# Sums a GpSimd step later, gate steps and weight pieces dealt over more units

### What does this kernel compute?

```python
x = x + 0.5 * L0_ffn(layernorm(x))     # phase 0, "F0"
x = x + L0_attn(layernorm(x))          # phase 1, "A0": 16 heads of 64, window 64
x = x + 0.5 * L0_ffn(layernorm(x))     # phase 2, "F0"
x = x + 0.5 * L1_ffn(layernorm(x))     # phase 3, "F1": 64 experts of width 64
x = x + L1_attn(layernorm(x))          # phase 4, "A1"
x = x + 0.5 * L1_ffn(layernorm(x))     # phase 5, "F1"

def L0_ffn(flat):                      # D = 128, 8 experts of width 512, top 2
    probs = softmax(flat @ router_w.T)
    combine = top2_weights_scattered(probs)          # T x 8
    out = sum over e of mlp(flat, w_fc[e], w_proj[e]) * combine[:, e:e+1]
    return out + mlp(flat, shared_fc, shared_proj)
def mlp(x, fc, proj): return square(relu(x @ fc.T)) @ proj.T
```

### Which lines change?

GpSimd adds group k at unit 2k + 8 instead of 2k + 7 (the last group stays at 2k + 7), and after the unit's rounding instead of before it. What follows the last sum (turning it back, x_add, the next norm and router) stands one unit later behind an F0 item: BEHIND_F0 is 2, and in A0 the steps for it are 2 and 7 instead of 1 and 6. The first item's 20 gate steps stand in units 0 to 5 instead of 0 to 4, TensorE turns the gates at unit 7 instead of 5, and its first router product stands behind the first up product instead of before it. A W0 piece's hi part comes one unit earlier; lo parts stand two units behind their hi part in every phase, as they did in F1 alone. VectorE takes xtlo and the first lo piece before the router's parts. The gate steps between two F0 items stand in units 11 to 17 instead of 11 to 15. ScalarE gets one wait on the last sum before it writes chunk 5 of q and k in A0.

```diff
@@ -180,9 +180,9 @@
         return placed
 
 
-A0 = Attention("A0", 2, DH0, 3, 9, 6, [
+A0 = Attention("A0", 2, DH0, 3, 9, 7, [
     (0, "QK", 4, 0), (1, "QK", 5, 0), (2, "QK", 6, 0), (3, "QK", 7, 0), (7, "V", 2, 0), (8, "V", 3, 0),
-    (9, "QK", 0, 1), (10, "QK", 1, 1), (12, "QK", 2, 1), (13, "QK", 3, 1), (14, "V", 0, 1), (15, "V", 1, 1)], add_step=1)
+    (9, "QK", 0, 1), (10, "QK", 1, 1), (12, "QK", 2, 1), (13, "QK", 3, 1), (14, "V", 0, 1), (15, "V", 1, 1)], add_step=2)
 A1 = Attention("A1", 4, DH1, 2, 10, 6, [
     (0, "QK", 2, 0), (3, "QK", 3, 0), (8, "QK", 0, 1), (9, "V", 0, 1), (12, "QK", 1, 1), (15, "V", 1, 1)],
     early=(10, 12, 13, 14), add_step=2)
@@ -202,9 +202,10 @@
 RSTD, TURN_XN, XT_HI = {"F0": LAG + 1, "F1": LAG}, {"F0": LAG + 4, "F1": LAG + 3}, {"F0": LAG + 4, "F1": LAG + 3}
 ROUTE = {"F0": LAG + 6, "F1": LAG + 5}
 
-BEHIND_F0 = 1
-START_GATES = {0: (1, 2, 3, 4), 1: (5, 6, 7, 8, 9), 2: (10, 11, 12, 13), 3: (14, 15, 16, 17), 4: (18, 19, 20)}
-TURN_GATES = {"F0": 0, "F1": 0, "A": 1, "start": 5}
+BEHIND_F0 = 2
+START_GATES = {0: (1, 2, 3), 1: (4, 5, 6, 7), 2: (8, 9, 10, 11), 3: (12, 13, 14), 4: (15, 16, 17), 5: (18, 19, 20)}
+TURN_GATES = {"F0": 0, "F1": 0, "A": 1, "start": 7}
+SUMMED = {2 * k + LAG + (3 if k < GROUPS - 1 else 2): k for k in range(1, GROUPS)}
 GATED = {2 * k + LAG + 2: k for k in range(GROUPS)}
 SPREAD = {4 * q + LAG + 2: q for q in range(PAIRS)}
 SPREAD_COPY = {4 * q + LAG + 3: q for q in range(PAIRS)}
@@ -215,7 +216,7 @@
 
 GATE_ACT = {("F0", "F0"): 12, ("F0", "F1"): 12, ("F1", "F1"): 11, ("A0", "F0"): 18, ("A1", "F1"): 17}
 GATE_DVE = {
-    ("F0", "F0"): {11: (1, 2), 12: (3, 4, 5, 6, 7, 8, 9, 10), 13: (11, 12, 13, 14), 14: (15, 16, 17), 15: (18, 19, 20)},
+    ("F0", "F0"): {11: (1, 2, 3), 12: (4, 5, 6), 13: (7, 8, 9), 14: (10, 11, 12), 15: (13, 14), 16: (15, 16, 17), 17: (18, 19, 20)},
     ("F0", "F1"): {11: (1, 2), 12: (3, 4), 13: (5, 6, 7, 8), 14: (9, 10, 11), 15: (12, 13, 14)},
     ("F1", "F1"): {11: (1, 2, 3), 12: (4, 5, 6, 7), 13: (8, 9, 10, 11), 14: (12, 13, 14)},
     ("A0", "F0"): {17: (1, 2), 18: (3, 4, 5), 19: (6, 7, 8, 9, 10), 20: (11, 12, 13, 14), 21: (15, 16, 17, 18, 19, 20)},
@@ -241,24 +242,21 @@
     return c - BEHIND_F0 if is_ffn(prv) and PHASES[prv[0]] == "F0" else c
 
 
-def gated_group(ph, it, c):
-
-    if PHASES[ph] == "F0" and c in GATED:
-        return ph, it, GATED[c]
+def of_unit(table, ph, it, c):
+
+    if PHASES[ph] == "F0" and c in table:
+        return ph, it, table[c]
     prv = preceding(ph, it)
-    if is_ffn(prv) and PHASES[prv[0]] == "F0" and c + NU0 in GATED:
-        return *prv, GATED[c + NU0]
+    if is_ffn(prv) and PHASES[prv[0]] == "F0" and c + NU0 in table:
+        return *prv, table[c + NU0]
     return None
 
 
-def pair_spread(ph, it, c):
-
-    if PHASES[ph] == "F0" and c in SPREAD_COPY:
-        return ph, it, SPREAD_COPY[c]
-    prv = preceding(ph, it)
-    if is_ffn(prv) and PHASES[prv[0]] == "F0" and c + NU0 in SPREAD_COPY:
-        return *prv, SPREAD_COPY[c + NU0]
-    return None
+def spread_step(table, ph, it, c):
+
+    if (ph, it) == (0, 0) and c in (LAG + 2, LAG + 3, LAG + 4):
+        return of_unit(table, ph, it, c - 1)
+    return of_unit(table, ph, it, c)
 
 
 def late(u, lag, ph, it):
@@ -546,7 +544,7 @@
             return t[:].rearrange("p c k -> p (c k)")
 
 
-        P0 = add_pieces(w0_in, flat(w0hi), flat(w0lo), NC0 * 256, lambda n: (0, 0, -1 if n < STAGES else CPP * n // 2 - 4))
+        P0 = add_pieces(w0_in, flat(w0hi), flat(w0lo), NC0 * 256, lambda n: (0, 0, -1 if n < STAGES else CPP * n // 2 - 5))
         PA0 = add_pieces(wqkv_in, wqkv_hi[:], wqkv_lo[:], 3 * HEADS * DH0, lambda n: (0, 1, 3 + 3 * n))
         P1 = add_pieces(w1_in, flat(w1hi), flat(w1lo), NC1 * 256, lambda n: (2, (3 + 3 * n) // NU0, (3 + 3 * n) % NU0))
         PA1 = add_pieces(wa1_in, wa1_hi[:], wa1_lo[:], 1024 + P, lambda n: (3, 0, 8 + 4 * n))
@@ -653,9 +651,6 @@
                 nxt = following(ph, it)
                 for c in range(UNITS[PHASES[ph]]):
                     pieces_hi(ph, it, c)
-                    group = gated_group(ph, it, c)
-                    if group and group[2]:
-                        sum_of_group(*group)
                     if c == 6 and (ph, it) == (3, 0):
 
                         pool.wait_ge(down_done.sem, down_done.at(ph, it, 0))
@@ -667,8 +662,11 @@
                             if name == "QK":
                                 parts_of(ph + 1, 0, i)
                     parts_of_unit(ph, it, c)
+                    group = of_unit(SUMMED, ph, it, c)
+                    if group:
+                        sum_of_group(*group)
                 if PHASES[ph] == "F0" and not is_ffn(nxt):
-                    for k in (6, 7, 8):
+                    for k in (k for c, k in SUMMED.items() if c >= NU0):
                         sum_of_group(ph, it, k)
 
             def attention_item(ph, it):
@@ -858,6 +856,9 @@
                         if it:
 
                             act.wait_ge(scores.sem, scores.at(ph, it - 1, 2 * i + 2))
+                        elif i == 5:
+
+                            act.wait_ge(acc_summed.sem, acc_summed.at(ph, 0, 0))
                         nc.scalar.activation(qk0[:, i, :, :].rearrange("p w n -> p (w n)"), b[:],
                                              ACT.Copy).then_inc(qk_ready.sem, 1)
                     else:
@@ -931,7 +932,7 @@
         def _(dve):
             def pieces_lo(ph, it, step):
 
-                for i in piece_at.get((ph, it, step - (2 if PHASES[ph] == "F1" else 0)), ()):
+                for i in piece_at.get((ph, it, step - 2 if step >= 2 else -2), ()):
                     piece_lo(i)
 
             def piece_lo(i):
@@ -1138,10 +1139,10 @@
                 prv, nxt = preceding(ph, it), following(ph, it)
                 if c == Y_UNITS[PHASES[ph]][-1] + 1 and prv and not is_ffn(prv):
                     y_of(prv[0], ATTENTION[PHASES[prv[0]]], 1)
-                pair = pair_spread(ph, it, c)
+                pair = spread_step(SPREAD_COPY, ph, it, c)
                 if pair:
                     spread_copy(*pair)
-                group = gated_group(ph, it, c)
+                group = of_unit(GATED, ph, it, c)
                 if group:
                     gated_of(*group)
                 if (ph, it) == (0, 0):
@@ -1287,6 +1288,8 @@
             for step in range(3):
                 stats_of(0, 0, step)
             xn_of(0, 0)
+            xt_lo_of(0, 0, MISC)
+            piece_lo(0)
             dve.wait_ge(dma_ident, 16)
             dve.wait_ge(dma_router, 16)
             for split, cols in ((router0, slice(0, E0)), (router1, slice(E0, E0 + E1))):
@@ -1295,9 +1298,7 @@
             for split, cols in ((router0, slice(0, E0)), (router1, slice(E0, E0 + E1))):
                 nc.vector.tensor_tensor(split[:, 1, :], router[:, cols], split[:, 0, :].bitcast(F32),
                                         ALU.subtract).then_inc(router_split, 1)
-            xt_lo_of(0, 0, MISC)
-
-            for i in range(STAGES):
+            for i in range(1, STAGES):
                 piece_lo(i)
             for ph, kind in enumerate(PHASES):
                 for it in range(BATCHES):
@@ -1356,11 +1357,9 @@
 
             def spread_at(ph, it, c):
 
-                if PHASES[ph] == "F0" and c in SPREAD:
-                    spread(ph, it, SPREAD[c])
-                prv = preceding(ph, it)
-                if is_ffn(prv) and PHASES[prv[0]] == "F0" and c + NU0 in SPREAD:
-                    spread(*prv, SPREAD[c + NU0])
+                pair = spread_step(SPREAD, ph, it, c)
+                if pair:
+                    spread(*pair)
 
             def turn_cw(ph, it):
 
@@ -1520,6 +1519,9 @@
                         pe.wait_ge(w_lo, P0[0] + (2 * c + 1) // CPP + 1)
                     if ph == 0 or it or c >= len(A_UPS["A0"]):
                         up_of_tokens(ph, it, c)
+                    if (ph, it, c) == (0, 0, 0):
+                        pe.wait_ge(router_split, 4)
+                        route(0, 0)
                     last_y(ph, it, c)
                     if c == turn_gates_at(ph, it):
                         turn_cw(ph, it)
@@ -1745,8 +1747,6 @@
 
             pe.wait_ge(dma_ident, 16)
             turn_xn(0, 0, MISC)
-            pe.wait_ge(router_split, 4)
-            route(0, 0)
             for ph, kind in enumerate(PHASES):
                 for it in range(BATCHES):
                     if kind == "F0":
```

### What does the profiler show before the change?

The page is one execution under the profiler, slowest core; times in us unless marked ns, Lnnn a source line. Parts: engine busy times, 40 slices in busy tenths (PEclk is TensorE's granted clock), DMA queues, the critical chain, the costliest instruction groups (busy, mean ns, idle before and its releaser), DMA issues.

```text
span 438.9 us, 8611 instructions; the slowest of 8 cores (436.1 to 438.9 us)
## 1 busy us (share of the span) xinstructions
PE 374.5 (85%) x2844; PEld 324.8 (74%) x2844; DVE 312.5 (71%) x938; ACT 281.1 (64%) x660; POOL 204.7 (47%) x309
## 2 busy tenths in 40 slices
PE   2658788798999989868797798799979999888997
PEld 1658677796777768767697688789956666788896
DVE  3797977765655575888688697784587875677843
ACT  2637564646777556747476566767678967566773
POOL 2456566563444343645654335315466742044053
PEclk9969898989999999988896899999979998999999
DMA  7637202200000001211210010000000000000000
GB/s 185 164 106 198 67 6 68 58 15 1 1 2 0 2 2 34 76 36 38 74 54 1 0 26 1 2 1 0 1 1 1 3 0 1 1 2 1 13 1 12
DMA packets 7889, 13.85 MB, mean 32 GB/s; under 512 B 1325, under 2 KB 4142, under 8 KB 7846
## 3 DMA queue, kind: packets, MB, share of 16 engines
q1 hardware_dynamic: 7846, 13.31, 11.0%
HBM read 13.04 MB, written 0.26 MB: 30 GB/s over the span
## 4 chain that ended last, share of the span: by engine, by line
PE 39%; DVE 16%; issue 15%; POOL 6%; ACT 3%; DVEq 0%; POOLq 0%; ACTq 0%
PE bank L1315 8%; PE bank L1316 7%; PE bank L1317 7%; PE bank L1682 4%; POOL hhi L647 3%; DVE h_f L1194 3%; PE bank L1705 3%; DVE hlo L1133 3%; PE bank L1552 2%; PE bank L1671 2%; PE bank L1648 2%; DVE masked L1223 2%; PE bank L1673 2%; DVE xn L965 2%; POOL probs L700 1%
## 5 line engine op out<-in xcount | busy, mean ns | idle before, releaser
L753 ACT ACTIVATE r_f<-bank 128x512 f32<-128x512 f32 (+1 forms) x140 | 82.0, 586 | 45.7 <-PE bank L1317 44.7
L1133 DVE TENSOR_TENSOR hlo<-h_f,hhi 128x512 fp32r<-128x512 f32 (+1 forms) x108 | 81.9, 758 | 17.0 <-POOL hhi L647 14.9
L700 POOL TENSOR_SCALAR probs<-probs,rsums 128x128 f32<-128x128 f32 (+1 forms) x128 | 50.9, 411 | 47.5 <-DVE rsums L1237 47.2
L1194 DVE TENSOR_TENSOR h_f<-bank,r_f 128x512 f32<-128x512 f32 x64 | 43.9, 689 | 34.4 <-PE bank L1552 32.2
L848 ACT ACTIVATE probs<-masked,negmax 128x128 f32<-128x128 f32 (+1 forms) x128 | 53.5, 421 | 20.1 <-DVE negmax L1223 19.7
L650 POOL TENSOR_TENSOR hlo<-h_f,hhi 128x512 fp32r<-128x512 f32 x32 | 41.9, 1313 | 49.9 <-ACT hhi L769 49.9
L769 ACT ACTIVATE hhi<-h_f 128x512 fp32r<-128x512 f32 (+1 forms) x68 | 42.0, 618 | 36.1 <-DVE h_f L1194 35.0
L647 POOL TENSOR_SCALAR hhi<-h_f 128x512 fp32r<-128x512 f32 x72 | 51.7, 728 | 22.1 <-ACT h_f L761 22.1
L1315 PE MATMUL bank<-hhi,w0hi 128*128 128x256 f32 x144 | 47.2, 327 | 14.6 <-DVE gated L1117 12.8
L635 POOL TENSOR_TENSOR acc_sb<-acc_sb,gated 128x256 f32<-128x256 f32 x32 | 29.5, 921 | 61.7 <-DVE gated L1117 61.7
L1223 DVE CUSTOM_DVE_ANT_0 masked<-bank,consts 128x128 f32<-128x128 f32 (+1 forms) x128 | 36.0, 319 | 29.9 <-PE bank L1673 29.4
(11 more groups left out here) (161 smaller groups left out, 1044.6 us busy)
## 6 DMA issues: line engine op xcount, KB each, us to landing
stage<-in_w SPq DMA_DIRECT2D x23, 384.0 KB, 3.2
stage<-in_wqkv SPq DMA_DIRECT2D x4, 384.0 KB, 4.4
wout<-in_wout SPq DMA_DIRECT2D x1, 512.0 KB, 6.3
sel<-in_sel SPq DMA_DIRECT2D x1, 384.0 KB, 9.1
stage<-in_wa SPq DMA_DIRECT2D x1, 384.0 KB, 3.2
x<-in_x SPq DMA_DIRECT2D x2, 128.0 KB, 5.2
wo<-in_wo SPq DMA_DIRECT2D x1, 256.0 KB
out<-x SPq DMA_DIRECT2D x2, 128.0 KB, 1.9
```

What stands on the lines that cost most here:

```text
L700: ins = nc.gpsimd.tensor_scalar(p, p, rsums[:, u % PR, t:t + 1], 1.0, ALU.mult, ALU.mult)
L753: nc.scalar.activation(r_f[:, g % RR, 0:n], bank[g % UPB][:, 0:n], func).then_inc(act_made.by(g), 1)
L1133: nc.vector.tensor_tensor(hlo[:, g % RING, 0:n], h_f[:, g % HR, 0:n], hhi[:, g % RING, 0:n].bitcast(F32), ALU.subtract).then_inc(lo_made.b ...
L1194: ins = nc.vector.tensor_tensor(h, bank[gate_bank(ph, it, c)][:], r, ALU.mult)
```

### What were the times without the change?

| what | value |
|---|---|
| median of 3 runs | 440.67 us |
| profiled execution: its own time / span of its slowest core | 440.65 / 438.9 us |
| TensorE matmul busy | 374.5 us (85%) |
| VectorE, ScalarE, GpSimd busy | 312.5, 281.1, 204.7 us |
| 15 to 30 us: TensorE, VectorE busy; granted clock | 7.53, 12.49 of 15 us; 0.77 |
| 45 to 90 us: TensorE, VectorE, GpSimd busy | 36.20, 34.45, 27.10 of 45 us |
| 210 to 250 us: TensorE busy; granted clock | 32.21 of 40 us; 0.83 |
| TensorE's waits for GpSimd's sums, whole span | 4.1 us in 2 waits |

### Faster or slower?

The edit saved 1.7% of the run time.

The changed kernel takes 434.02 us (median of four runs, 433.15 to 456.33); beside it the kernel before took 440.9 us. The ratio is 0.9833, with a 95% interval of 0.9801 to 0.9864: faster by 6.0 to 8.8 us of 440.9, about 7.4. Differences of about 1 us between two kernels lie inside the intervals. The forecast was 435.2 us.

The account below looks back on a forecast made before the run. In the F0 phases no engine is full; fixed orders that wait on each other bound them. The terms 2.5 + 3.5 + 2.0 - 1.5 - 1.0 gave 5.5 us less, 435.2 us, range 430.0 to 440.3 us.

Parts of the forecast that it names:

- this cycle: F0 phases: GpSimd waits for a gated group, VectorE for the rounding behind it, TensorE for a gated bank or lo part.
- a quarter of TensorE's waits: TensorE's 6.6, 3.9 and 4.0 us and VectorE's 7.5 us for roundings, 14.5 us counted: 3.5 us less.
- 2.0 us for the last sum: Two waits for the last sum, 4.1 us in all, come a unit later: half counted, 2.0 us less.
- 1.5 us for later gates: Phase 3's gates come a unit later, where TensorE already waits 2.2 us for them: 1.5 us more.
- 1.0 us for later preparation: Later preparation and a fourth sum in the tail before attention may cost 1.0 us.
- The start: First item: gates turned at unit 7 save 2.5 of TensorE's 6.6 us wait, earlier first up product included.
- way to a slower end: VectorE bounds the start, nothing gained; three item borders cost about 1.5 us each: 443 us; slower by over 0.2%: 0.15.
- The later lo pieces only move work: Lo parts of weight pieces made later only move work; one reason to count just a quarter of 14.5 us.

### Why the direction and size came out, and which steps did not hold

The forecast was 435.2 us, 5.5 us less than 440.67; the changed kernel took 434.02 us, by the ratio 7.4 us less.

**The main cause: GpSimd rounds first and adds behind it.** With only this order changed in the kernel before, the time was 434.46 us (ratio 0.9816, 8.1 us less), where the whole change gave 434.02 (0.9833). Before, GpSimd stood in front of a sum until VectorE had made the gated group, with the next rounding behind the sum, and VectorE then waited for that rounding: 14.9 us over the span, 3.0 us with the order alone.

The prediction named this cycle but sized it too small. It counted 3.5 us, a quarter of TensorE's waits behind it, and 2.0 us for the last sum. Less its 1.5 us for later gates and 1.0 us for later preparation that is 3.0 us net, where everything that touches the sums, put alone into the kernel before, gave 8.9 us. The quarter was a guess over the wrong waits: TensorE's wait for gated banks even rose with the order alone, from 12.8 to 15.4 us over the span, while the kernel got 8.1 us faster. What fell was VectorE's idle time.

Is it the clock? The granted clock of the slowest core rose from 0.946 to 0.960 with the whole change, and the same 2844 matmuls took 368.1 us instead of 374.5, 6.4 of the 7.5 us that its span lost. But another core, with a granted clock of 0.965 before and 0.964 after and with 367.3 and 367.7 us of matmuls, went from 437.1 to 430.7 us, also 6.4 us. So the gain does not need the clock. It shows as faster matmuls on one core and as less idle time on the other. The prediction had no term for the clock.

**The start, counted at 2.5 us, gives nothing that can be measured.** The step was that two up and two down products go ahead while VectorE makes the first gates. They do: unit 6 of the first item started 6.8 us sooner. But at unit 11 the lead was 0.9 us. TensorE's 6.6 us for the gates had turned into 7.0 us for the lo parts of weight pieces, which VectorE makes too, and VectorE was busy 13.40 of the 15 us from 15 to 30 us (12.49 before). With the first item put back to the old order the kernel took 434.6 us, the same within the intervals. This is what the prediction had as part of its way to a slower end, that VectorE bounds the start. At the first unit of the second item the changed kernel was 2.8 us ahead, close to the 2.5 us by chance: 2.0 of them were there with the first item put back as well.

**The wait for the last sum, counted at half of 4.1 us, went almost wholly** (0.3 us left). What that is worth was not told apart: moving only the order, which left 3.2 us of this wait, and all that touches the sums differ by 1.1 us, inside the intervals.

**The 1.5 us for the gates of phase 3 were too few.** TensorE waited 2.2 us for them at the phase's start and 2.2 us at the border between its two items, 4.4 us in all. With everything that touches the sums put alone into the kernel before, these waits were 7.9 us. In the changed kernel TensorE first waits 3.9 us for the last weight piece and then 0.5 us for the gates, and 3.6 us at the border, together 8.0 us.

**"The later lo pieces only move work" was wrong.** Put back behind the first item they cost 4.0 us (438.04 against 434.02), 3.2 us by the ratios. Before, VectorE stood at the head of its order until a piece had been rounded: 4.7 us for the attention weights and 6.1 us for phase 3's weights. Two units later the hi part is ready, and both waits are gone. The price is the wait of 3.9 us for the last piece at the start of phase 3, but it costs nearly nothing: without it TensorE waited as long for the gates (7.9 us against the 8.0 us above). Most of the gain, 2.7 of the 3.2 us in the traces, was there before phase 2, so it goes with the attention weights.

**The gates spread to unit 17 cost 3.2 us (3.6 us by the ratios), and were in no term of the sum.** The prediction had them only in its way to a slower end, at about 1.5 us for each of three borders, with 443 us for that end, although three times 1.5 us on top of 440.67 give 445. TensorE waited 3.3 and 4.5 us at the borders inside phases 0 and 2. With this table alone put back the kernel took 430.79 us. The last gate step stood in the last unit of the item and its first reader in unit 0 of the next, and TensorE came to it 3.35 us before VectorE had done it.

So the total, 7.4 us against 5.5, was near by errors that offset each other, and that is luck: sums and lo pieces were worth more than counted, the gates between items took 3 to 4 us back, the gates of phase 3 waited longer than counted, and the start gave nothing. The parts do not add: the sums give 8.9 us alone, but putting them back in the changed kernel costs only 3 to 4 us (438.0 us). Gates that are late at the borders in both kernels, and lo pieces that free VectorE as well, are likely reasons; no run tells them apart.

**What is not settled.** The order alone was not tried inside the changed kernel, only the sums as a whole. The start was not tried with the gates between items put back as well. Nor was the shift of one unit tried with the gates of phase 3 held where they were.

### What carries over to other kernels?

Where two engines feed each other in fixed orders, put the piece that the other one waits for ahead of the piece that waits for the other: rounding before sum gave 8.1 us for three moved lines. Look for what such a change can give in the idle time of the engine in the middle of the cycle (14.9 us before, 3.0 us after) and not only in the waits of the one at its end, which rose here. That idle time is a bound and no forecast: with the lo pieces put back VectorE waited only 4.0 us for these roundings, and the kernel still took 438.04 us. Steps that a later item needs may be spread thinly, but the last one has to stand as far ahead of its reader as the engines lie apart, or every border returns what the items have gained. A wait that goes on one line may come back on another that the same engine feeds: sum the waits of the stretch before a gain is counted.

### What did the runs show of the hardware?

Work of VectorE and GpSimd that overlaps gets longer. These are the groups from 56 to 98 us of the kernel before, VectorE's and then GpSimd's (busy us, mean ns of one):

```profile
L1133 DVE TENSOR_TENSOR hlo<-h_f,hhi 128x512 fp32r<-128x512 f32 x21 | 16.7, 795 | 7.0 <-POOL hhi L647 7.0
```

```profile
L647 POOL TENSOR_SCALAR hhi<-h_f 128x512 fp32r<-128x512 f32 x19 | 11.7, 629 | 0.0
```

and of the changed kernel, with the waits down and the two engines busy at the same time more often:

```profile
L1134 DVE TENSOR_TENSOR hlo<-h_f,hhi 128x512 fp32r<-128x512 f32 x20 | 19.2, 976 | 3.0 <-POOL hhi L645 3.0
```

```profile
L645 POOL TENSOR_SCALAR hhi<-h_f 128x512 fp32r<-128x512 f32 x18 | 15.3, 854 | 9.7 <-ACT h_f L759 9.5
```

In the mean a lo part took 181 ns more, 3.6 us for the 20 in this stretch, and a rounding 225 ns more, 4.1 us for 18. Over the whole span the same 938 instructions of VectorE took 319.6 us instead of 312.5, and the same 309 of GpSimd 211.7 instead of 204.7. Sorted by overlap, on all cores: the 128x512 lo parts during which GpSimd did nothing took 682 ns in the mean before and after, the others 834 ns before and 908 ns after. Part of the idle time that was freed went into that; how much of it the span paid was not measured. The Trainium skill, page "SBUF — State Buffer", section "Who interferes with whom", says that a VectorE instruction with two inputs in SBUF contends with a GpSimd instruction that reads SBUF. Both inputs of the lo part and the input of the rounding lie there, and the traces agree with it, with 682 ns without overlap and 834 ns with it in the kernel before.

TensorE ran slower behind a stop than before it. Three neighbouring windows of the changed kernel, around the wait of 3.35 us at the border in phase 0 (window, its length, busy us of each engine, then the granted clock, DMA share and GB/s):

```profile
52.00:56.00 4.00, 0.66 (x7) 0.41 (x5) 3.79 (x13) 0.60 (x1) 0.39 (x1) 1.00 0.00 0
56.00:59.00 3.00, 3.00 (x16) 2.47 (x14) 2.53 (x4) 1.15 (x3) 1.31 (x2) 0.57 0.01 3
59.00:62.00 3.00, 3.00 (x23) 2.83 (x22) 1.48 (x4) 1.74 (x4) 0.62 (x1) 0.86 0.00 0
```

Through the stop the granted clock was 1.00, the 2.4 GHz level; right behind it it was 0.57, so mostly the 1.2 GHz level, with TensorE busy all the time, and then 0.86. In the timeline a 128x256 matmul starts every 0.12 us before the stop and every 0.21 to 0.22 us from 56.6 us on. At this border the units came 4.2 us later against the kernel before (median over the cores), more than the 3.35 us of waiting; the slower matmuls are the likely rest, which no run shows apart.
